# Paced turns, banks counted in the order of blocks, and one split tile in the paired blocks of the first pass

## The diff under test

The turns get their places from a list of paces (`PACES`): for each row, the most spread placing that still ends before the first phase that needs the result. The order of the middle stages is found with a model that counts banks, with shorter latencies. In stage 3 a paired visit's plain phase no longer waits for the row that only its squared phase needs. In the first stage, paired blocks of rows 1 to 11 split one tile of four, and the blocks ahead are spread among the paired ones; VectorE adds the two halves of `total` at a row's end, so that one matmul with `ones` is left. At the start the `u` loads come first and in eighths, TensorE and VectorE no longer begin by waiting for all weights and presets, and two presets move from GpSimd to VectorE.

```diff
-STEPS = {
-    1: (("turn", 1), ("take", 2), ("add", 3), ("stats", 4), ("root", 5), ("grow", 6), ("split", 7)),
...
-}
+CHAIN = {
+    1: (("add",), ("stats",), ("root", "grow"), ("split",)),
+    2: (("add",), ("stats",), ("root", "grow"), ("split",), ("stats2",), ("root2", "grow2"), ("split2",)),
+    3: (("split", "keep"), ("outer",), ("dots",)),
+    4: (("split",),),
+    5: (("add",),),
 }
+PACES = ((2, 2, 4, 2.0), (2, 2, 4, 1.0), (1, 1, 3, 1.0), (1, 1, 2, 1.0), (1, 1, 2, 0.5), (1, 1, 2, 0.34), (0, 0, 1, 0.5),
+         (0, 0, 1, 0.25), (0, 0, 0, 0.0))
+PAIRED_FIRST = 1
+LAST_SPLIT_ROW = 11
-WINDOW = {2: 3, 3: 3, 4: 6}
-TAKE_US = 8.0
-LATENCY = {1: 14.0, 2: 22.0, 3: 9.0, 4: 9.0}
+RELEASE_US = 7.0
+LATENCY = {1: 10.0, 2: 16.0, 3: 7.0, 4: 6.0}
+BANKS_OF_ROW = {2: (1, 1), 3: (2, 0), 4: (1, 0)}
...
     for r in range(1, NB):
-        if r + window - 1 < NB:
-            out += [Visit(1, r + window - 1, j, False) for j in range(r + window - 1, NB)]
-        out += [Visit(1, r, j, True, True) for j in range(r)]
+        ahead = [Visit(1, r + window - 1, j, False) for j in range(r + window - 1, NB)]
+        paired = [Visit(1, r, j, True, r > LAST_SPLIT_ROW) for j in range(r)]
+        first = min(len(ahead), 4)
+        out += ahead[:first]
+        spread = [((k + 0.5) / max(len(ahead) - first, 1), v) for k, v in enumerate(ahead[first:])]
+        spread += [((k + 1.0) / len(paired), v) for k, v in enumerate(paired)]
+        out += [v for _, v in sorted(spread, key=lambda item: item[0])]
...
-    def needs(self, v):
+    def needs(self, v, squared):
...
-        return made + ([(v.s, v.j)] if v.paired else [])
+        return made + ([(v.s, v.j)] if v.paired and (squared or v.s < 3) else [])
...
-            at = [min(w.final + offset, limit) for _, offset in STEPS[w.s]]
+            chain = CHAIN[w.s]
+            for take, turn, begin, pace in PACES:
+                if w.final + max(take, begin + int(pace * (len(chain) - 1))) <= limit:
+                    break
+            at = [("turn_h", w.final)] if w.s == 2 else []
+            at += [("copy_h", w.final + take)] if w.s == 2 else []
+            at += [("take", w.final + take), ("turn", w.final + turn)]
+            for k, names in enumerate(chain):
+                at += [(name, w.final + begin + int(pace * k)) for name in names]
...
             for done, step in ph.steps:
-                if step == ("keep" if done.s == 3 else "take"):
-                    free += [(b, done) for b in held.pop((done.s, done.r))]
+                if step == "take":
+                    free += [(b, done) for b in held.pop((done.s, done.r), ())]
...
+            def row_sums(w):
+                pe.wait_ge(total_ready, w.r)
+                return product(ps[D:2 * D, w.bank["lone"], :], ones[:, :], total[:, 0, :])
...
                 if v.paired and v.ends_row:
-                    pe.wait_ge(summed, ph.summed)
-                    for k in range(2):
-                        last = product(ps[D:2 * D, w.bank["lone"], :], ones[:, :], total[:, k, :])
+                    last = row_sums(w)
...
-            pe.wait_ge(ready, 2)
-            pe.wait_ge(preset, 5)
-            pe.wait_ge(weights_loaded, 16 * 5)
+            pe.wait_ge(ready, 4)
...
+                if v.s == 1 and v.paired:
+                    presum(ph)
+
+            def presum(ph):
...
+                dve.sem_inc(summed, 1)
+                if v.ends_row:
+                    nc.vector.tensor_tensor(total[:, 0, :], total[:, 0, :], total[:, 1, :], ALU.add).then_inc(total_ready, 1)
```

More of the change, by code:

```diff
@@ L39 @@
 PE_STEPS = ("turn_h", "turn")
-STEPS = {
-    1: (("turn", 1), ("take", 2), ("add", 3), ("stats", 4), ("root", 5), ("grow", 6), ("split", 7)),
[L42 to L46, removed]
-}
+CHAIN = {
[4 more added lines that the diff above has]
+    5: (("add",),),
+}
+PACES = ((2, 2, 4, 2.0), (2, 2, 4, 1.0), (1, 1, 3, 1.0), (1, 1, 2, 1.0), (1, 1, 2, 0.5), (1, 1, 2, 0.34), (0, 0, 1, 0.5),
+         (0, 0, 1, 0.25), (0, 0, 0, 0.0))
+PAIRED_FIRST = 1
+LAST_SPLIT_ROW = 11
 SPLIT_TILES = {1: SPLIT, 2: SPLIT, 3: SPLIT, 4: SPLIT, 5: 2}
-WINDOW = {2: 3, 3: 3, 4: 6}
-TAKE_US = 8.0
-LATENCY = {1: 14.0, 2: 22.0, 3: 9.0, 4: 9.0}
-PAIRED_US = {2: 5.3, 3: 5.3, 4: 3.0}
-DIAGONAL_US = {2: 3.0, 3: 5.3, 4: 3.0}
+RELEASE_US = 7.0
+LATENCY = {1: 10.0, 2: 16.0, 3: 7.0, 4: 6.0}
+PAIRED_US = {2: 5.2, 3: 5.2, 4: 2.95}
+DIAGONAL_US = {2: 3.4, 3: 5.7, 4: 3.4}
+BANKS_OF_ROW = {2: (1, 1), 3: (2, 0), 4: (1, 0)}
 class Visit:
@@ L108, in middle_visits @@
     left = {i: [i] + list(range(i)) for i in range(NB)}
-    begun, t = [], 0.0
+    held = {i: 0 for i in range(NB)}
+    whole = sum(BANKS_OF_ROW[s])
+    free, releases = ACC_BANKS - 2, [(RELEASE_US, 2)]
+    t = 0.0
     while any(left.values()):
[L111 to L118, removed]
+        first = min(i for i in left if left[i])
+        closed = [i for i in range(NB) if not held[i]]
+        candidates = [(i, c) for i in range(NB) if held[i] for c in left[i] if c in next_ready]
+        candidates += [(i, i) for i in closed[:2]]
         best = None
         for i, c in candidates:
-            if c != i and c not in next_ready:
+            at = max(t, own_ready[c], next_ready[c] if c != i else 0.0)
+            opens = BANKS_OF_ROW[s][0] if c == i else whole - held[i] if i else 0
+            if c == i == 0:
+                opens = whole
+            kept = 0 if i == first else whole - held[first]
+            have = free + sum(n for when, n in releases if when <= at)
+            for when, n in sorted(releases):
+                if opens and have < opens + kept and when > at:
+                    at, have = when, have + n
+            if opens and have < opens + kept:
                 continue
-            at = own_ready[c] if c == i else max(own_ready[c], next_ready[c])
-            key = (max(at, t), i, c != i, c)
+            key = (at, i, c != i, c)
             if best is None or key < best:
                 best = key
+                taken = opens
         at, i, paired, c = best
-        if i not in begun:
-            begun.append(i)
+        free += sum(n for when, n in releases if when <= at) - taken
+        releases = [(when, n) for when, n in releases if when > at]
+        held[i] += taken
         left[i].remove(c)
@@ L134, in middle_visits @@
             next_ready[i] = t + LATENCY[s]
+            releases.append((t + RELEASE_US, held[i]))
     return out
@@ L183, in _phases @@
         for v in self.visits:
-            if held and (v.s > 3 or held.ends_row and (held.s, held.r) in self.needs(v)):
+            if held and (v.s > 3 or held.ends_row and (held.s, held.r) in self.needs(v, not v.plain)):
                 self._add(held, True)
@@ L214, in _splits @@
             squares += ph.squared
-            ph.tiles = SPLIT_TILES[v.s]
+            ph.tiles = SPLIT_TILES[v.s] if v.s > 1 or not v.paired else PAIRED_FIRST
             busy = any(name not in PE_STEPS for q in self.phases[max(ph.n - 1, 0):ph.n + 1] for _, name in q.steps)
@@ L231, in _steps @@
         for ph in self.phases:
-            for key in self.needs(ph.visit):
+            for key in self.needs(ph.visit, ph.squared):
                 first.setdefault(key, ph.n)
@@ L240, in _steps @@
             assert limit >= w.final, (w.s, w.r, w.final, limit)
-            at = [min(w.final + offset, limit) for _, offset in STEPS[w.s]]
[L242 to L245, removed]
+            chain = CHAIN[w.s]
[7 more added lines that the diff above has]
+                at += [(name, w.final + begin + int(pace * k)) for name in names]
+            placed.append((w, at))
+            limit = min(limit, w.final + take)
+        for w, at in reversed(placed):
+            for name, n in at:
                 self.phases[n].steps.append((w, name))
@@ L266, in _banks @@
                 if b not in w.bank:
+                    if not free:
+                        free += [(bank, done) for q in self.phases[ph.n:ph.n + 2] for done, step in q.steps
+                                 if step == "take" and done.final < ph.n for bank in held.pop((done.s, done.r), ())]
                     bank, previous = free.pop(0)
@@ L343, in build @@
         x_stored = [sem(f"x_stored{k}") for k in range(NX)]
-        u_loaded = [sem(f"u_loaded{k}") for k in range(4)]
+        u_loaded = [sem(f"u_loaded{k}") for k in range(NB // 2)]
         weights_loaded = sem("weights_loaded")
@@ L355, in build @@
         summed = sem("summed")
+        total_ready = sem("total_ready")
         h_ready = sem("h_ready")
-        var_ready = sem("var_ready")
-        std_ready = sem("std_ready")
         x_done = sem("x_done")
@@ L361, in build @@
         dots_ready = sem("dots_ready")
+        var_ready = sem("var_ready")
+        std_ready = sem("std_ready")
         step = sem("step")
@@ L425, in _ @@
             for v in plan.visits:
+                if v.q == 1:
+                    sp.wait_ge(x_loaded[0], 16)
+                    sp.wait_ge(u_loaded[0], 16)
```

(56 more changed lines are left out.)

## What the kernel has to compute

```python
h = relu(layernorm(x));  x = x + adj @ (h * (u >= 0.1) / 0.9)                         # step 0
h = relu(layernorm(x));  deg = maximum(adj.sum(1, keepdims=True), 1)
x = x + relu(concatenate([h, adj @ h / deg], 1) @ W.T)                                # step 1
h = relu(layernorm(x));  x = x + 1 - 0.1 * h - 0.01 * (h * (adj @ h)).sum(1, keepdims=True)  # step 2
h = relu(layernorm(x));  w = adj * adj
for W, b in ((W0, b0), (W1, b1), (W2, b2)):
    h = (w @ h) @ W.T + b                                                             # step 3
x = x + h
```

## The kernel as it stood

| what | value |
|---|---|
| median of three runs | 3351.92 us |
| profiled execution, and its span | 3352.98 us, 3351.2 us |
| busy: TensorE, VectorE, ScalarE, GpSimd | 3236.6, 2449.2, 1958.2, 129.5 us |
| granted TensorE clock: whole run, 900 to 1000 us, 1650 to 1800 us, 2100 to 2500 us | 0.979, 0.91, 0.89, 0.96 |
| TensorE busy in 100 to 600, 900 to 1300, 1650 to 1800, 1800 to 2500 us | 500.0 of 500, 356.7 of 400, 136.6 of 150, 684.1 of 700 us |
| one add into `total` (128 x 1024) | 1.22 us |
| one `lo` of 128 x 1536, of 128 x 1024 | 1.77 us, 1.23 us |
| first stage, 600 to 900 us: TensorE, VectorE, data moved | 295.1 us, 217.4 us, 295 GB/s |

### Its profile

The page is one execution under the profiler, slowest core; times in us unless marked ns, Lnnn a source line. Parts: engine busy times, 40 slices in busy tenths (PEclk is TensorE's granted clock), DMA queues, the critical chain, the costliest instruction groups (busy, mean ns, idle before and its releaser), DMA issues. The chain is left out here.

```text
span 3351.2 us, 31889 instructions
## 1 busy us (share of the span) xinstructions
PE 3236.6 (97%) x11294; PEld 2053.0 (61%) x11294; DVE 2449.2 (73%) x3106; ACT 1958.2 (58%) x1379; POOL 129.5 (4%) x185
## 2 busy tenths in 40 slices
PE   7999999999888899999989999999999999999999
PEld 4666655444455566666656666666665666665555
DVE  7766666776777778888866778777886777765554
ACT  2343321100166677777746666666667888888886
POOL 2000000000000000000010000000000000000000
PEclk9999999999999999999989999999999999999999
DMA  8898888888644455555534445544557899999997
GB/s 335 346 343 330 328 319 299 310 298 288 226 171 171 167 187 202 204 200 197 202 127 170 171 167 195 190 178 179 191 203 279 323 342 340 339 372 375 386 375 268
DMA packets 123500, 862.24 MB, mean 257 GB/s; under 512 B 15373, under 2 KB 15822, under 8 KB 20942
## 3 DMA queue, kind: packets, MB, share of 16 engines
q1 hardware_dynamic: 115200, 838.91, 67.7%
q0 software_dynamic: 6912, 18.88, 1.6%
q10 hardware_dynamic: 1230, 2.43, 0.2%
HBM read 851.77 MB, written 8.39 MB: 257 GB/s over the span
## 5 line engine op out<-in xcount | busy, mean ns | idle before, releaser
L825 DVE TENSOR_TENSOR lo<-adj,hi 128x1536 fp32r<-128x1536 f32 (+1 forms) x920 | 1549.6, 1687 | 627.9 <-ACT hi L696 604.8
L511 PE MATMUL ps<-hi,h 128*128 128x512 f32 (+1 forms) x4208 | 1501.9, 484 | 0.1
L696 ACT ACTIVATE hi<-adj 128x1536 fp32r<-128x1536 f32 (+1 forms) x626 | 899.7, 1439 | 857.4 <-PE ps L511 503.9
L511 PEld LDWEIGHTS ps<-hi,h 128*128 128x128 f32 (+1 forms) x4208 | 803.8, 192 | 579.6 <-issue 469.0
L511 PE MATMUL ps<-adj,h_whole 128*128 128x512 f32 (+1 forms) x2112 | 1104.1, 606 | 39.2 <-DVE h L779 39.2
L689 ACT ACTIVATE adj<-adj 128x2048 f32<-128x2048 f32 x528 | 993.6, 1900 | 18.7 <-DMA adj<-adj_in 10.8
L511 PE MATMUL ps<-lo,h 128*128 128x512 f32 (+1 forms) x2624 | 764.5, 396 | 6.4 <-DVE lo L825 4.9
L511 PEld LDWEIGHTS ps<-lo,h 128*128 128x128 f32 (+1 forms) x2624 | 492.8, 189 | 138.2 <-DVE lo L825 21.0
L511 PEld LDWEIGHTS ps<-adj,h_whole 128*128 128x128 f32 (+1 forms) x2112 | 394.9, 192 | 256.7 <-issue 166.1
L511 PE MATMUL ps<-adj,h_raw 128*128 128x512 f32 x816 | 374.0, 594 | 21.4 <-DVE h L779 21.4
L818 DVE TENSOR_SCALAR hi<-adj 128x1536 fp32r<-128x1536 f32 (+1 forms) x294 | 263.9, 898 | 80.7 <-ACT adj L689 57.1
(11 more groups left out here) (88 smaller groups left out, 942.3 us busy)
## 6 DMA issues: line engine op xcount, KB each, us to landing
adj<-adj_in SPq DMA_DIRECT2D x800, 1024.0 KB, 4.9
x_s<-xb POOLq DMA_DIRECT2D x48, 128.0 KB, 4.6
xb<-x_s POOLq DMA_DIRECT2D x48, 128.0 KB, 4.3
xb<-x_in POOLq DMA_DIRECT2D x32, 128.0 KB, 5.7
u<-u_in ACTq DMA_DIRECT2D x4, 512.0 KB, 16.7
out<-xb POOLq DMA_DIRECT2D x16, 128.0 KB, 2.2
wide<-wide_in ACTq DMA_DIRECT2D x1, 128.0 KB
w<-w_in ACTq DMA_DIRECT2D x1, 64.0 KB
```

The costliest lines, as they stand in the source:

```text
L511: return nc.tensor.matmul(out, st, moving, start=start, stop=False, skip_group_check=True)
L696: nc.scalar.activation(hi[:, z % NH, 0:ph.tiles, :], adj[:, slot, 0:ph.tiles, :], ACT.Copy).then_inc(hi_act, 1)
L825: nc.vector.tensor_tensor(lo[:, z % NH, 0:ph.tiles, :], adj[:, slot, 0:ph.tiles, :], hi[:, z % NH, 0:ph.tiles, :].bitcast(F32), ALU.subtra ...
```

## Expected

TensorE was taken to bound the kernel nearly everywhere; 20 us from the first pass, 6 at the start, 30 from turns and 20 from the clock sum to 76 us off 3351.9, about 3276 us, range 3230 to 3325 us.

## Measured

Change in run time: -3.0%.

The changed kernel takes 3250.78 us (median of four runs, 3249.55 to 3251.65); the kernel before took 3352.43 us in the same comparison. The ratio is 0.9696, with a 95% interval from 0.968 to 0.9713: 101.7 us less, where 76 us less was forecast (3276 us, range 3230 to 3325 us). The profiled execution took 3251.65 us, its span is 3249.9 us.

What follows compares the result with a forecast made beforehand.

Steps and rivals of the forecast that it cites:

- the clock term: Whole run, around TensorE's gaps: of the 70 us that the lowered clock costs, 20 us were expected back.
- The idle term: TensorE's waits at turns: most of 21.7 us for lhs and perhaps a third of 39 us for h go, 30 us.
- The first stage: First pass: splitting one tile in 66 blocks 11 us, merging sums 13 us, less 4 us for VectorE; 20 us.
- The start: First wait for h, 21.4 us, behind weights that the first block does not need; 6 us counted without them.
- The way to the slower side: VectorE late through rows 8 to 11, blocks ordered before their h; gaps and clock cost 90 us: 3366 us; slower 0.08.

## Looking back

### Why the direction was right and the forecast gain too small

The change took 101.7 us off the time; the forecast was 76 us. The main cause is the place of one turn. In stage 3 of the kernel before, TensorE came to the turn of each row one phase before VectorE had copied the sums that it reads, and waited 1.45 us, 15 times, 21.7 us in all; behind 14 of these waits the granted clock fell from 2.4 to 1.2 GHz for 3.4 to 10.2 us, 88.8 of the 95.6 us at half clock in that stage. The change puts the turn one phase later. That step, made in the kernel before with nothing else than the steps that follow the turn, took 47.3 us off (3352.8 to 3305.5 us); undone in the changed kernel it cost 46.6 us (3250.8 to 3297.4 us). Stage 3 moved by 49 us in either case.

**What failed was the size of the clock term.** The prediction took 20 us back from the clock. Half clock fell from 142.2 to 54.6 us in the whole kernel; taken as half lost, this is worth an estimated (142.2 - 54.6)/2 = 44 us. In stage 3 the halving can be checked: 82 us less at half clock went with 39 us less busy time for the same matmuls (810.5 to 771.2 us). The prediction knew that the clock cost about 70 us, but spread it over all gaps and supposed that less than a third would go. Over 60% of the half clock (88.8 of 142.2 us) stood in stage 3 behind the very waits that it had already counted as removed: 44 us more by the same halving, twice the 21.7 us of the waits. That wait and clock are two costs is shown by one run: with the wait kept and six matmuls of zeros put into it, half clock in stage 3 went from 95.6 to 10.2 us and the kernel gained 35.0 us. The Trainium skill, "TensorE: Matmul & The Clock Gate", section "HAM oscillation — how this bites in real kernels", tells of a kernel that waits once in each round of a loop and pays the clock anew each time, and counts the loss as half of the time at half clock. The traces agree in kind; in size an estimate by that rule is (95.6 - 10.2)/2 = 43 us for the filled wait, and the stage gained 37.3 us.

**The idle term was right in sum, by luck.** The prediction took 30 us of standing time from the turns: most of the 21.7 us for `lhs`, and a third of the 39 us for `h` behind the start. Outside the start, TensorE's standing time fell by 28.9 us (93.2 to 64.3), but it was made of other parts. `lhs` waits fell by 20.3 us, as forecast. The waits for `h` fell by 31 us, far more than a third; whether the order of the middle stages, the tighter chains or the relaxed need did this, no run tells. Another 16 us of waits at the turns of other stages, which the prediction did not count, went too. Against this, waits for `lo` rose from 4.9 to 19.4 us, and those for the squared block, for `hi` and for the column sums came to 12.9, 7.5 and 3.8 us: 39 us of new waits. So stage 2, where most of these lie, gained only 11.0 us, and it still spends 30.7 us at half clock.

**The first stage came out as counted, in part by luck.** Splitting one tile of 66 blocks was put at 11 us and merging the column sums at 13 us, less 4 us that VectorE would take back: 20 us; it measured 19.9. Without the split the kernel took 3257.3 us, 6.5 us more. VectorE binds in the longer rows, as was said: row by row (from the starts of matmuls) row 8 gained 2.03 us where 2.15 were due, row 9 2.01 of 2.30, row 10 only 0.89 of 2.46, row 11 0.44 of 2.62, and row 12, with whole blocks again, lost 0.55 us where a gain of 0.86 was due. VectorE thus took 5.6 us and not 4. Rows 14 and 15 made up for it: they gained 2.39 us each where 0.86 were due, since in each of them the kernel before waited 1.3 us at a turn, and the changed one does not. One add into the sums (128 x 1024) takes 1.22 us before and after, two of them in every paired block. The Trainium skill, "VectorE: DVE Perf Modes", section "The TRN2 errata — SBUF-src ops pay a fixed extra latency per instruction", gives (N + 151)/0.96 ns for an f32 add of two tensors, an estimate of 1.22 us for 1024 elements, and the trace agrees.

**The start** gave 6.8 us where 6 were counted for no longer waiting for the weights. The first wait is now 14.7 us long, not 21.4. The weights were not alone in it: in the trace of before, the presets on GpSimd ended at 14.3 us, shortly before VectorE began at 16.1, so with the weights alone out of the way it could have begun at most 1.8 us earlier. So the number held, but not by the weights alone; the changed kernel waits for neither, and VectorE begins its first statistics at 7.4 us.

The four terms as measured, 20 us in the first stage, 7 at the start, 29 of standing time and 44 of clock, come to 100 of the 101.7 us; the first overlaps a little with the last two.

**The way to the slower side** was that VectorE would be late all through rows 8 to 11, and that hopeful latencies would order blocks before their `h` is there and so open new gaps. Little of it came: rows 8 and 9 lost 0.4 us of their due, and only rows 10 to 12 lost the rest of the 5.6 us. Waits for `h` fell; the 39 us of new waits are for other things, and no run shows whether the latencies made them.

**Open.** With the turn of stage 3 moved alone that stage takes 790.6 us, in the changed kernel 780.4. By the halving 8.5 of these 10 us are clock (30.7 against 13.7 us at half clock). They are shared among the paces of the chain, the relaxed need of plain phases and the order, and no run here separates them; nor was the gain of stage 2 taken apart by a run.

### What to carry to other kernels

Price a short wait of TensorE together with the clock behind it: look at the granted clock in the stretch after the wait, and take half of the time at half clock on top. Here that makes an estimated 21.7 + 44 = 66 us for the waits of stage 3; placing the turn later took 20 us of waits away and made the stage 49 us shorter, as 30.7 us at half clock stayed. A consumer on TensorE that reads what another engine has yet to copy did best behind the next block's matmuls, level with the copy and not before it. Busy share hides this: in stage 3 TensorE was busy 96.5% of the time before and 98.8% after, while the stage lost 7% of its length, because at the lower clock the same 2988 matmuls were counted as 39 us more work.

### What the runs showed that was not expected

Behind a wait of only 1.45 us, with the small products of a turn after it, the clock fell to 1.2 GHz, and it stayed there for 3.4 to 10.2 us behind 14 of 15 such waits in stage 3, longer than the wait itself. Six bf16 matmuls of zeros in the wait prevented most of this: stage 3's mean clock went from 0.94 to 0.99 though the zeros add nothing to any sum. And the small products of a turn did not lower the clock by themselves: they are the same in the changed kernel, where half clock in stage 3 is 13.7 us.
